# Three phases of one core: last rows normalised one phase later, key constants in one transfer, the feed-forward's first down block by pieces

## What was changed

- Attention's last 512 rows: their statistics, square root, scale and stores are taken out of attention and put at the start of retention (`xstats`, `xnorm`, `xn`), with tiles of their own for the statistics.
- The key constants (cosine, sine, decay and one more) become one array and one transfer, issued from ACT's queue instead of SP's; the decay is held once per head and broadcast in GpSimd's product. The six larger constants are issued only after this transfer and the first two context tiles have landed, and two waits for constants ahead of PE's transposes go.
- In the FFN, the diagonal that makes the row of down scales is made by one GpSimd operation at the phase's start, and its product stands ahead of the first transposes; the 22 small DVE products that scale the gate and up columns become two GpSimd ones. The first block's casts and copies are all on DVE.
- The first down block is multiplied piece by piece: as each of its first five pieces is cast, all four products take its matmuls; the last piece ends them.
- The scheduler's rule `alone`, which attention had, holds for DVE's casts in the FFN as well: the next GpSimd operation in the plan starts after the cast. The addition of the very last 128 rows moves from GpSimd to DVE.

The scheduler's assumed lengths change with it (0.67 for 0.95 us in block 0, for one). The diff, cut to its core:

```diff
@@ -1190,24 +1185,24 @@
                 w.wait_ge(wo_mm, num[it])
+                dve.scalar_tensor_tensor(y[:, :], bank_of(it)[:, :], US, y[:, :], ALU.mult, ALU.add).then_inc(wo_dve, 1)
+                if (b, qb) == FINAL:
+                    continue
                 if ahead:
-                    w.wait_ge(sd_act, num[("wonorm", *ahead, 0)])
-                    w.wait_ge(rs_dve, 2 * num[("wonorm", *ahead, 0)])
-                dve.scalar_tensor_tensor(y[:, :], bank_of(it)[:, :], US, y[:, :], ALU.mult, ALU.add).then_inc(wo_dve, 1)
+                    w.wait_ge(sd_act, num[("wonorm", *ahead)])
+                    w.wait_ge(rs_dve, 2 * num[("wonorm", *ahead)])
                 w.wait_ge(wo_dve, num[it])
...
             elif kind == "wonorm":
-                b, qb, k0 = key
-                n, end, ahead = num[it], out_rows(b, qb, k0)[1], half_ahead(b, qb)
+                n, ahead = num[it], half_ahead(*key)
                 w.wait_ge(sd_act, n)
...
                     w.wait_ge(tn_act, num[("woout", *ahead, 3)])
-                dve.reciprocal(rs[:, k0:end], sd[:, k0:end]).then_inc(rs_dve, 1)
+                dve.reciprocal(rs[:, :], sd[:, :]).then_inc(rs_dve, 1)
                 w.wait_ge(rs_dve, 2 * n - 1)
-                dve.scalar_tensor_tensor(mr[:, k0:end], ag[:, k0:end, 0], -1.0, rs[:, k0:end], ALU.mult, ALU.mult
-                                         ).then_inc(rs_dve, 1)
+                dve.scalar_tensor_tensor(mr[:, :], ag[:, :, 0], -1.0, rs[:, :], ALU.mult, ALU.mult).then_inc(rs_dve, 1)
...
@@ -1716,8 +1713,24 @@
             scores(n, n)
+
+
+    def last_rows():
+        def made(k):
+            done.add(("xstats", k))
+            if has(*(("xstats", i) for i in range(4))):
+                put("ACT", ("xnorm",), 1.6, lambda: put("DVE", ("xnorm",), 0.3, scale))
+
+        def scale():
+            for k in range(4):
+                put("ACT", ("xn", k), 0.75, lambda k=k: put("SP", ("xn", k), 0.5))
+        for k in range(4):
+            put("DVE", ("xstats", k), 0.9, lambda k=k: made(k))
+
     loads.sort(key=lambda v: v[0])
-    flow.order["SP"] += [("ctx", 0, 2), ("ctx", 0, 3), ("constk",), ("consts",)]
+    flow.order["SP"] += [("ctx", 0, 2), ("ctx", 0, 3), ("consts",)]
+    put("ACT", ("constk",), 0.6)
+    last_rows()
...
@@ -1864,12 +1882,15 @@
                              ).then_inc(ct_in[t % 2], 16)
-            elif kind == "constk":
-                for dst, src in ((cosK[:, :, :], A["c_cosK"].rearrange("(t p) d -> p t d", p=P)),
-                                 (sinK[:, :, :], A["c_sinK"].rearrange("(t p) d -> p t d", p=P)),
-                                 (kd[:, :], A["c_kd"]), (gC[:, :], A["c_gC"])):
-                    sp.dma_start(dst, src).then_inc(constk_in, 16)
+            elif kind == "xn":
+                k = key[0]
+                r0 = (B - 1) * L + k * P
+                w.wait_ge(xn_act, num[it])
+                sp.dma_start(x1d[r0:r0 + P, :], xlast[k][:, :]).then_inc(xlast_out[k], 16)
             elif kind == "consts":
+                w.wait_ge(constk_in, NCONSTK)
+                for i in range(2):
+                    w.wait_ge(ct_in[i], 16)
                 for dst, src in ((cosQ[:, :], A["c_cosQ"]), (sinQ[:, :], A["c_sinQ"]), (gb[:, :], A["gb"]),
...
@@ -1920,7 +1941,18 @@
             kind, key, n = it[0], it[1:], num[it]
-            if kind == "split":
+            if kind == "constk":
+                act.dma_start(constk[:, :], A["c_k"]).then_inc(constk_in, 16)
+            elif kind == "xnorm":
+                w.wait_ge(init_pool, 1)
+                w.wait_ge(xag_dve, 4)
+                act.activation(xsd[:, :], xag[:, :, 1], ACT.Sqrt, bias=eps[:, 0:1]).then_inc(xsd_act, 1)
+            elif kind == "xn":
+                k = key[0]
+                w.wait_ge(xrs_dve, 2)
+                act.activation(xlast[k][:, :], xlast[k][:, :], ACT.Identity, bias=xmr[:, k:k + 1], scale=xrs[:, k:k + 1]
+                               ).then_inc(xn_act, 1)
+            elif kind == "split":
                 b, t = key
...
@@ -2016,7 +2048,17 @@
             kind, key, n = it[0], it[1:], num[it]
-            if kind == "split":
+            if kind == "xstats":
+                k = key[0]
+                dve.bn_stats(xst[:, k, :], xlast[k][:, :]).then_inc(xbn_dve, 1)
+                w.wait_ge(xbn_dve, n)
+                dve.bn_aggr(xag[:, k, :], xst[:, k, :]).then_inc(xag_dve, 1)
+            elif kind == "xnorm":
+                w.wait_ge(xsd_act, 1)
+                dve.reciprocal(xrs[:, :], xsd[:, :]).then_inc(xrs_dve, 1)
+                w.wait_ge(xrs_dve, 1)
+                dve.scalar_tensor_tensor(xmr[:, :], xag[:, :, 0], -1.0, xrs[:, :], ALU.mult, ALU.mult).then_inc(xrs_dve, 1)
+            elif kind == "split":
                 b, t = key
...
@@ -2175,7 +2217,8 @@
                     w.wait_ge(s_mm, num[("S", pb, pt)])
-                pool.tensor_tensor(kdr[t % 2][:, :], m1[:, :], kd[:, :], ALU.mult).then_inc(kd_pool, 1)
+                pool.tensor_tensor(kdr[t % 2][:, :].rearrange("p (h d) -> p h d", d=HD), m1[:, :].rearrange("p (h d) -> p h d", d=HD),
+                                   kd[:, :].unsqueeze(2).broadcast_to([P, H, HD]), ALU.mult).then_inc(kd_pool, 1)
             elif kind == "Q":
...
@@ -2260,8 +2302,6 @@
                 w.wait_ge(xr_in[k % 2], 16 * ((n + 1) // 2))
-                w.wait_ge(const_in, NCONST)
-                w.wait_ge(constk_in, NCONSTK)
                 for f in range(4):
...
@@ -2349,7 +2391,7 @@
     flow = Flow()
-    flow.rank = FRANK
+    flow.rank, flow.alone = FRANK, ("cast.d",)
     put, after = flow.put, flow.after
...
@@ -2393,7 +2435,7 @@
             done.add(("round", src))
-            caster[src] = "cast.a" if lighter() else "cast.d"
+            caster[src] = "cast.a" if src[0:2] != ("x", 0) and lighter() else "cast.d"
             put("ACT" if caster[src] == "cast.a" else "DVE", (caster[src], src), 0.12 + 0.0009 * wide if caster[src] == "cast.a" else
...
@@ -2464,7 +2506,8 @@
             pj.give(("down", *key))
-            put("POOL", ("y", *key), 1.45, lambda: (done.add(("rfree", 4 * n + k + 3)), summed()), lambda: has(("rows", NB + n, k)))
+            put("DVE" if key == LASTROWS else "POOL", ("ylast" if key == LASTROWS else "y", *key), 0.7 if key == LASTROWS else 1.45,
+                lambda: (done.add(("rfree", 4 * n + k + 3)), summed()), lambda: has(("rows", NB + n, k)))
...
@@ -2489,10 +2532,25 @@
                 row(NB + n + 4, i)
-        needs = [("cast", ("h", n, lo)) for lo, _ in ffn_pieces()] + [("d", c) for c in range(4)]
-        pe_item(G, NB + n + 0.25 * k, ("down", *key), 2.4, made, lambda: room(pj) and has(*needs), lambda: pj.take(("down", *key)))
+        pieces, weights = [("cast", ("h", n, lo)) for lo, _ in ffn_pieces()], [("d", c) for c in range(4)]
+        if n:
+            pe_item(G, NB + n + 0.25 * k, ("down", *key), 2.4, made, lambda: room(pj) and has(*pieces, *weights),
+                    lambda: pj.take(("down", *key)))
+        else:
+            pe_item(G, NB + 0.8 + 0.05 * k, ("down", *key), 0.44, made, lambda: has(pieces[-1]))
         if k == 0:
             loads.append((NB + n - 1.0, lambda: requant(n)))
+
+    def down_part(p):
+
+        lo, end = ffn_pieces()[p]
+
+        def begin():
+            if p == 0:
+                for k in range(4):
+                    pj.take(("down", 0, k))
+        pe_item(G, NB + 0.1 * p, ("part", p), 0.88 * (end - lo), None, lambda: has(("cast", ("h", 0, lo))) and (
+            p or room(pj, 4) and has(*(("d", c) for c in range(4)))), begin)
...
@@ -2512,13 +2570,14 @@
             done.add("sdrmm")
-            put("DVE", ("sdr", 1), 0.6, out)
+            put("DVE", ("sdr", 1), 0.6, out, lambda: has(("gatemm", 0, 0)))
...
             put("DVE", ("sdr", 2), 0.4, lambda: done.add("sdr"), lambda: has(("top", 1)))
-        put("DVE", ("sdr", 0), 0.8, lambda: done.add("diag"), lambda: has(("top", 0)))
-        pe_item(T, 0.12, ("sdr",), 1.0, made, lambda: room(pj) and has("diag"), lambda: pj.take(("sdr",)))
+        put("POOL", ("sdr", 0), 1.7, lambda: done.add("diag"))
+        put("POOL", ("gsc",), 0.4, lambda: done.add("gsc"), lambda: has(("top", 0)))
+        pe_item(T, -1.5, ("sdr",), 2.0, made, lambda: room(pj) and has("diag"), lambda: pj.take(("sdr",)))
...
@@ -2868,10 +2924,15 @@
                                   ).then_inc(r_dve, 1)
+            elif kind == "ylast":
+                i = place_of(NB + key[0], key[1])
+                w.wait_ge(r_dve, num[("residual", *key)])
+                w.wait_ge(*arrived(NB + key[0], key[1]))
+                dve.tensor_tensor(xr[i][:, :], xr[i][:, :], sg[(NGATED + 4 * NB - 1) % 3][:, :], ALU.add).then_inc(ylast_dve, 1)
             elif kind == "stats":
...
                 c = 4 * (m % 2) + k
-                w.wait_ge(y_pool, num[("y", m, k)])
+                w.wait_ge(*summed(m, k))
                 if n > 4:
...
@@ -2896,7 +2957,17 @@
```

(96 more changed lines are left out.)

32 lines of the change are left out of this document (15 added, 17 removed).

## The computation

```
def _layernorm(x, axis=-1, eps=1e-05):
    m = jnp.mean(x, axis=axis, keepdims=True)
    v = jnp.var(x, axis=axis, keepdims=True)
    return (x - m) / jnp.sqrt(v + eps)
...
    q = _xpos(q, downscale=False)
    k = _xpos(k, downscale=True)
    sim = jnp.einsum('bhnd,bhsd->bhns', q, k) * _decay_mask(L, H)[None]
    ret = jnp.einsum('bhns,bhsd->bhnd', sim, v)
    ...
    return ret * gate @ out_w.T + out_b
...
    xq = _act_fake_quant(x, clip_x[0])
    gate = jnp.einsum('bsh,ih->bsi', xq, _weight_fake_quant(w_gate))
    up = jnp.einsum('bsh,ih->bsi', xq, _weight_fake_quant(w_up))
    h = _act_fake_quant(jax.nn.silu(gate) * up, clip_down[0])
    return jnp.einsum('bsi,hi->bsh', h, _weight_fake_quant(w_down))
...
    x = _layernorm(x + _L0_attn_ref(x, ...), axis=-1)
    x = _layernorm(x + _L0_xattn_ref(x, ctx_1024, ctx_1024, ...), axis=-1)
    x = _layernorm(x + _L0_ffn_ref(x, ...), axis=-1)
```

## The kernel as it stood

| what | value |
| --- | --- |
| time, median of 3 runs | 1864.24 us (1863.15 to 1866.96) |
| the profiled execution, its time and its span | 1863.1 us, 1861.3 us |
| PE, DVE, ACT, POOL busy over the span | 91%, 75%, 57%, 57% |
| mean granted TensorE clock | 0.968 |
| 980 to 1000 us: PE busy, DVE busy, clock, DMA share | 14.00 us, 7.60 us, 0.83, 0.72 |
| 1000 to 1010 us: PE busy, DVE busy, clock, DMA share | 3.68 us, 4.93 us, 0.74, 0.60 |
| 1575 to 1595 us: PE busy, DVE busy, clock | 6.97 us, 13.40 us, 0.58 |
| 1595 to 1625 us: PE busy, DVE busy, ACT busy, clock | 26.31 us, 19.17 us, 14.58 us, 1.00 |
| 1625 to 1755 us: PE busy, DVE busy, clock | 129.18 us, 111.27 us, 1.00 |
| 1796 to 1818 us: PE busy, DVE busy, POOL busy, clock | 18.95 us, 21.65 us, 12.64 us, 1.00 |
| 1818 to 1840 us: PE busy, DVE busy, POOL busy, clock | 19.86 us, 21.62 us, 12.41 us, 1.00 |

### One profiled run, no edit

The page is one execution under the profiler, slowest core; times in us unless marked ns, Lnnn a source line. Parts: engine busy times, 40 slices in busy tenths (PEclk is TensorE's granted clock), DMA queues, the critical chain, the costliest instruction groups (busy, mean ns, idle before and its releaser), DMA issues. The chain is left out here.

```text
span 1861.3 us, 37218 instructions
## 1 busy us (share of the span) xinstructions
PE 1696.8 (91%) x13426; PEld 764.8 (41%) x13426; DVE 1392.4 (75%) x3069; ACT 1053.7 (57%) x1865; POOL 1056.4 (57%) x999
## 2 busy tenths in 40 slices
PE   5898999989999999998787899999999997799897
PEld 2433343433433344333233455545455553344343
DVE  7687756786677866678654977878778777688798
ACT  5346655675556655566642556555465454465587
POOL 4049867687685967869862664645655555000054
PEclk9999999999999999999897999999999999899999
DMA  8302112231113211212224223322232221561085
GB/s 274 116 17 60 55 29 58 70 93 42 24 50 95 88 35 37 74 54 78 86 86 157 70 81 98 112 84 91 85 108 76 75 92 57 189 236 48 23 315 188
DMA packets 125263, 172.27 MB, mean 93 GB/s; under 512 B 24600, under 2 KB 75160, under 8 KB 124184
## 3 DMA queue, kind: packets, MB, share of 16 engines
q1 hardware_dynamic: 119704, 161.37, 27.0%
q10 hardware_dynamic: 5376, 8.52, 1.4%
HBM read 106.38 MB, written 38.14 MB: 78 GB/s over the span
## 5 line engine op out<-in xcount | busy, mean ns | idle before, releaser
L1153 DVE CUSTOM_DVE_ANT_0 a_mx<-a_mx,a_mqk 128x128 f32<-128x128 f32 (+3 forms) x512 | 241.9, 512 | 131.2 <-PE a_mx L1353 130.4
L963 ACT ACTIVATE a_P<-a_mx 128x512 f32<-128x512 f32 (+3 forms) x441 | 199.7, 498 | 148.7 <-PE a_mx L1371 79.7
L1236 POOL TENSOR_TENSOR a_P<-a_P 128x512 f32<-128x512 f32 (+3 forms) x202 | 194.0, 987 | 107.9 <-PE a_o L1383 95.3
L1367 PE MATMUL a_mx<-a_Qs,a_Ks 128*128 128x512 f16 (+3 forms) x768 | 231.2, 334 | 17.3 <-ACT a_P L963 5.5
L1353 PE MATMUL a_mx<-a_Ks,a_Qs 96*128 96x512 f16 (+3 forms) x768 | 227.2, 332 | 10.7 <-DVE a_nm L1153 3.9
L963 ACT ACTIVATE share<-a_mx 128x512 f32<-128x512 f32 (+3 forms) x327 | 145.4, 492 | 107.4 <-PE a_mx L1371 59.6
L1236 POOL TENSOR_TENSOR a_P<-a_P,share 128x512 f32<-128x512 f32 (+3 forms) x199 | 184.3, 955 | 27.9 <-ACT share L963 17.4
L1156 DVE TENSOR_REDUCE a_nm<-a_mx 128x1 f32<-128x512 f32 x256 | 164.7, 684 | 30.9 <-PE a_mx L1353 30.0
L2217 PE MATMUL r_pj<-share,cth 128*128 128x512 f16 x672 | 172.6, 391 | 6.9 <-PEq L123 5.5
L2937 PE MATMUL f_pj<-f_xqT,f_wgu 128*128 128x512 bf16 x704 | 158.3, 381 | 2.3 <-ACT f_sg L2779 2.3
L2217 PE MATMUL r_pj<-r_xTh,share 128*128 128x512 f16 x512 | 157.9, 381 | 2.6 <-DVE r_xTl L2064 1.7
(11 more groups left out here) (294 smaller groups left out, 4027.1 us busy)
## 6 DMA issues: line engine op xcount, KB each, us to landing
x_scratch<-rows SPq DMA_DIRECT2D x60, 256.0 KB, 2.0
rows<-x_scratch SPq DMA_DIRECT2D x56, 256.0 KB, 4.5
lead<-in_xT SPq DMA_DIRECT2D x24, 512.0 KB, 4.6
lead<-in_ctxT SPq DMA_DIRECT2D x38, 256.0 KB, 2.8
h_scratch<-f_h SPq DMA_DIRECT2D x3, 2816.0 KB, 9.2
f_h<-h_scratch SPq DMA_DIRECT2D x3, 2816.0 KB, 14.3
a_Ks<-a_kph SPq DMA_DIRECT2D x256, 32.0 KB, 1.9
a_Qs<-a_qph SPq DMA_DIRECT2D x256, 32.0 KB, 1.9
```

The costliest lines, as they stand in the source:

```text
L963: act.activation(Pf[pf.at[key]][:, off:512], pb[:, off:512], ACT.Exp).then_inc(p_exp, 1)
L1153: dve.tensor_tensor_reduce(bank_of(it)[:, 0:n], bank_of(it)[:, 0:n], mqk[:, 512 - n:512], 1.0, -3e38, ALU.add, ALU.max, nm[:, col:col + 1] ...
L1236: pool.tensor_tensor(total[:, off:512], total[:, off:512], Pf[pf.at[key]][:, off:512], ALU.add).then_inc(add_pool, 1)
L1367: m = pe.matmul(pb[:, off:512], Ks[s][:, j, kt * P:(kt + 1) * P], Qs[s][:, j, qb * 512 + off:(qb + 1) * 512], start=True, stop=not diag)
```

## Timing with the edit

About level: a run takes 0.33% less time than it did.

The changed kernel takes 1857.79 us in the median of 11 runs (1853.33 to 1861.18), the kernel before 1864.24 us (1861.02 to 1869.65). The ratio is 0.9967, 95% interval 0.9957 to 0.9978: 6.4 us faster, less than half of the 13.5 us forecast, and just outside the range at its upper end.

The account below looks back on a forecast made before the run. Three places, each with its own limit: retention's start (barrier, transfers), FFN's first block (ScalarE, then VectorE), down stage (VectorE). Gains 3 + 6.5 + 5 = 14.5 us, less 1 us, gave 1850.7 us, range 1845 to 1857.

Parts of the forecast that it names:

- 3 us at retention's start: Retention's start: barrier 2.5 us earlier as attention's last normalisation leaves, plus 0.5 us for key constants; 3 us gained.
- 6.5 us in the FFN's first gate and up block and the gap before it: FFN's start: 5.5 us from the first gate-and-up block, 1 us from the scale row's product leaving the gap.
- 5 us in the down stage: FFN's down stage: first block by pieces, casts kept apart from GpSimd in seven blocks, and the last addition; 5 us gained.
- less 1 us: Whole kernel: 1 us taken off the summed gain for the new fixed order fitting less well somewhere.
- The forecast of 5.5 us: First gate-and-up block: ScalarE, then VectorE's scale products, pace it at 2.46 us per column tile, TensorE needs 1.73; 5.5 us gained.
- The 1 us for the gap before the first gate: FFN's head: the scale row's product leaves the gap before the first gate; 1 us gained, an estimate.
- the early end of TensorE's work on the first block: Down stage: by pieces, TensorE's first-block work ends about 3 us earlier, but VectorE takes most of that back.
- 0.5 us for each of seven blocks: Down stage: a cast overlapping GpSimd takes 1.50 us instead of 0.69; keeping them apart gives about 0.5 us per block.
- 2.5 us were forecast for it: Attention to retention: attention's last normalisation ends at 983.82 us, its residual near 981.3, so the barrier comes 2.5 us earlier.
- the way to a slower time: GpSimd, waiting for casts, delays additions and product buffers, and retention's replanned order loses some microseconds: about 1869 us; slower 0.02.
- The forecast that the long wait for context tiles would stay: Retention's start: the wait to 1003.88 us for context tiles behind large constants stays; the key constants gain only 0.5 us.

## Afterwards

### Why the prediction was right in direction and wrong in size

It forecast 1850.7 us (1845 to 1857), a gain of 13.5 us; measured were 1857.79 us, a gain of 6.4 us. It summed three parts: 3 us at retention's start, 6.5 us in the FFN's first gate and up block and the gap before it, and 5 us in the down stage, less 1 us.

**The main cause of the gain** is the FFN's first gate and up block, where 22 tiny scale products no longer stand in VectorE's stream. With them there, ScalarE waited for VectorE, and TensorE for ScalarE. Putting only these back on VectorE left the kernel at 1862.15 us (ratio to before 0.9983, against 0.9967 for the whole change; the intervals overlap a little), and lengthened the gate and up stage from 160.3 to 163.85 us, or by 5.5 us against traces of equal clock (158.36 us). The forecast of 5.5 us was the right size, and its path held, but 2.4 of the 5.5 us lay in the second block, which the forecast did not name; the stage went from 165.2 to 160.3 us. The 1 us for the gap before the first gate came out as well: 7.39 to 6.45 us, though no run separates what shortened it. In the changed kernel's trace, 36 matmuls at the first block's start took 9.83 us, and 7.93 us in another trace whose code is the same up to there. TensorE had idled between transposes ahead of them in both, and the granted clock was 0.61 in the first 5 us after the first gate, against 1.00 in the trace with 7.93 us. Of this 1.9 us no run shows whether the change gains or loses it.

**The step that failed: the down stage, -5 us forecast, +2.2 us measured** (98.0 to 100.2 us). I counted the early end of TensorE's work on the first block, which multiplying it piece by piece would bring, and 0.5 us for each of seven blocks from keeping VectorE's casts and GpSimd's additions apart.
- This term missed by 7.2 us, the whole forecast by 7.1 us. In its middle the stage is bound by VectorE, busy 21.65 of 22 us before the change, and nothing of VectorE's work went away. Over the whole stage it was busy 86.6 us before and 87.6 us after, since one addition and one cast came to it, and idle 11.4 us before and 12.7 us after.
- TensorE's early finish came: the second block's matmuls began 10.9 us after the first down matmul instead of 13.2. But multiplying by pieces makes the four products of that block end together. VectorE idles 1.67 us before the first scaling, then has four at once; ScalarE, without a free integer buffer, waits 1.97 us for the next cast; and TensorE waits for casts in turn, so that the third block began 2.8 us later than before (25.5 against 22.7 us). With the first block multiplied whole, all else kept, the stage took 98.1 us again. Pieces thus cost about 2 us (100.1 to 100.6 us in five traces that have them beside the rule) and saved nothing.
- A cast takes 0.69 us alone and up to 1.5 us beside an addition, and I priced the rule as if it removed that overlap. It starts the addition after a cast, but the 1.27 us addition then meets the next one (1.38 us for that cast): all 46 or 47 casts together fell only from 36.7 to 35.6 us. GpSimd's additions did drop from 1.44 to 1.27 us each, off the path. Without the rule, but with pieces, the stage took 103.5 us in a single run; but this run also had another order and more waits of TensorE, and in two spells at 1.2 GHz its matmuls took 1.5 us (36 in 10.80 for 9.30 us) and 1.6 us (44 in 11.28 for 9.67 us) longer. With the rule and no pieces the stage equals the kernel before, which has neither. So against the kernel before, the 3.5 us that I gave to the rule did not come; what it is worth beside pieces stays open.

That VectorE and GpSimd slow each other here is seen in both engines' rows. The Trainium skill, page "GPSIMD Engine Reference", section "1. Specifications", says that GpSimd's SBUF interfaces are shared with VectorE and contend with instructions of VectorE that have two SBUF inputs or run in a two-port mode. The trace agrees in that a cast took 0.69 us alone and 1.38 us beside an addition, and an addition 1.27 us alone and 1.66 us beside casts; no row shows in which mode the casts ran.

**Retention's start, -3 us forecast: the sum came out near, by luck; the path did not hold.** By the ratios of the whole change (0.9967) and of the new FFN alone (0.9980) attention and retention together gained 2.4 us, though these intervals overlap. The gap between the phases fell by 2.8 us (5.48 to 2.67 us); 2.5 us were forecast for it. The wait for key constants ended and brought VectorE's first key rotation 1.8 us forward within the phase (4.46 for 6.26 us), where I had the product it needs as done only shortly before; but nothing of this reached the phase's first scores (the products of queries and keys). For the scheduler, with the moved statistics and normalisation in its plan, put the key product of the fourth context tile behind a transpose of rows whose transfer lands 16.6 us into the phase, behind the large constants. TensorE stood 6.14 us before this transpose, the product ran 17.5 us into the phase, and retention's first scores came 2.3 us later within the phase (43.4 against 41.1 us). With this product put ahead of the transposes again, which gives TensorE the kernel before's order in the whole phase, it ran 9.0 us into the phase, the first scores came at 38.9 us, retention took 591.9 instead of 598.1 us, and the kernel 1851.48 us, ratio 0.9935 (0.9913 to 0.9956) to the kernel before: about 6 us better than the change as made, of which up to 1.5 us may be the clock at the phase's start. The 1 us that I took off for a new fixed order fitting less well somewhere was thus too small for this place; that a new order loses some microseconds in retention stood in the forecast only as the way to a slower time. What hid it is a later stretch, below, in which the clock was higher, and which no term of the forecast named.

The forecast that the long wait for context tiles would stay was right: the tiles behind the large constants landed 17.9 us after retention's first matmul in both kernels. Moving the key constants to ScalarE's queue and holding the large ones back changed which transfer came first, not when the last one landed. The Trainium skill, page "DMA: Bandwidth & Descriptors", section "Issuing engines are not separate DMA queues", says that transfers started by different engines run on the same 16 DMA engines and interleave. The traces agree in that the last of these tiles landed no sooner, while the 16 DMA engines were busy 0.79 of retention's first 17 us.

**The later stretch of retention: the clock.** Retention has 32 units of work, each on 512 rows of four heads. Between the seventh and the thirteenth the changed kernel is 3.2 us quicker (114.3 us against 117.5 us), which gives back the late start. It is not the faster decay product: with that product slowed from 1.05 to 1.29 us the stretch took 113.9 us. Nor is it TensorE's order, which is the same in both kernels from 45 us into the phase on, nor its waits, which sum to 5.8 us before and 5.6 us after. It is the granted clock, 0.97 in this stretch before and 1.00 after. In two places of it the same matmuls ran at 1.2 GHz in the kernel before and at 2.4 GHz in the changed one (the first three rows before, the last three after):

```profile
1140.56 0.23 PE L2286 MATMUL r_pj<-r_qh,r_kTh 32*128 32x128 f16 x4 [1.97 <-ACT r_gate L1961]
...
1141.50 3.46 PE L2217 MATMUL r_pj<-share,cth 128*128 128x512 f16 x8
...
1216.66 4.29 PE L2217 MATMUL r_pj<-share,cth 128*128 128x512 f16 x12
```
```profile
1140.93 0.23 PE L2326 MATMUL r_pj<-r_qh,r_kTh 32*128 32x128 f16 x4 [1.47 <-ACT r_gate L1993]
...
1141.86 1.90 PE L2260 MATMUL r_pj<-share,cth 128*128 128x512 f16 x8
...
1215.89 2.76 PE L2260 MATMUL r_pj<-share,cth 128*128 128x512 f16 x12
```

The two places differ by 1.56 and 1.53 us, together 3.1 of the 3.2 us. Both traces with the kernel before's retention have the two spells and take 117.3 and 117.5 us. Of the six with a changed retention five have none and take 113.9 to 114.6 us; the sixth has one, and a wait of 1.3 us, and takes 117.4 us. Ahead of each spell before, TensorE had waited for ScalarE, 1.97 and 1.72 us; in the changed kernel it waited 1.47 and 1.58 us. Why the clock fell in the one and not in the other is open: a wait of 1.70 us was not followed by a fall in one trace, and one of 1.58 us was in another.

### What to carry to other kernels

Where engines' streams are fixed in advance, work moved to the head of a phase also changes the order of what stands there: read, after the change, which instruction stands behind one that waits for a transfer (here TensorE stood 6 us before one product). Before a later stretch is put down to the new order, compare the granted clock in it (here 0.97 and 1.00 over 117 us, which is 3 us). In a stage bound by one engine only work taken from that engine counts; bringing the others' work forward can even bunch its load. And tiny operations are priced by where they stand: 22 products of 0.15 us set the pace of three engines.

### What the runs showed of the hardware

- The granted clock after a phase change. With 5.48 us between attention's last and retention's first matmul TensorE ran its first 24 matmuls in 7.8 us in both traces. With 2.66 us between them it was at 2.4 GHz from the start in two traces (24 in 5.34 us in one, 36 in 8.24 us in the other) and at 1.2 GHz for part of them in four (36 in 9.62 us in the changed kernel's). In these eight traces the shorter gap thus came with less time at the lower clock as well.
- The granted clock within a full stage. At two places in the middle of retention TensorE waits for ScalarE in all eight traces. In five of these sixteen cases, with waits of 1.58 to 1.97 us, it fell to 1.2 GHz soon after; in eleven, with waits of 1.46 to 1.70 us, it did not. In the kernel before two falls cost 1.56 and 1.53 us.
- GpSimd's product of 128x512 floats takes 1.05 us when one input is 16 values per partition, each broadcast over 32 elements, and 1.27 to 1.29 us when it is a full tile.
- Attention, nearly the same code throughout, ended between 980.5 and 987.9 us in eight traces, while the FFN's gate and up stage came out within 0.1 us wherever its code and the clock in its first block were the same (158.36 us in three traces, 160.26 to 160.33 us in three).
